# Scaled fields of a CIN layer laid out by element, running sums in buffers of their own

### What is the reference?

```python
for W in (f0, f1, f2):                      # f1, f2: (128 * 39, 128); all float32
    z = einsum('bfd,bgd->bfgd', x0, xk).reshape(b, f * g, d)
    xk = einsum('bpd,pm->bmd', z, W)        # cur; x0 is (1024, 39, 16)
    outs.append(xk)
z = sum(concatenate(outs, axis=1), axis=-1)
h = relu(concatenate([z, dense_ctx], 1) @ W_top1 + b_top1)
y = relu(h @ W_top2 + b_top2) @ W_top3
```

### What was edited?

`scaled_x` is laid out as [128, 128 elements, 27 places] in place of [128, 27 places, 128 elements]. A reduction's places now lie side by side (12 or 15 floats of a row of 27), and ScalarE writes a field's 128 values 27 floats (108 bytes) apart. VectorE's two running sums have buffers of their own, `sum_a` and `sum_b`, stored without gaps; the last step of each goes to its place in `scaled_x`. The first product of a tile into a running sum now waits for the last steps of the tile before, and no longer for its last reduction. What is computed, the order of the instructions and their number stay.

```diff
@@ -205,7 +206,8 @@
         cur0_low = sb("cur0_low", [P, 2, GN], F32R)
 
         x_col = sb("x_col", [P, QG, JT, FC])
-        scaled_x = sb("scaled_x", [P, PLACES, M])
+        sum_a, sum_b = sb("sum_a", [P, M]), sb("sum_b", [P, M])
+        scaled_x = sb("scaled_x", [P, M, PLACES])
         cur1 = sb("cur1", [P, CUR1_RING, M])
 
         x_block = sb("x_block", [P, 2, JT, RB * FC])
@@ -533,7 +535,7 @@
                     act.wait_ge(acc_steps, NST * (t - 1) + (R0 if c == SCALED[0] else R1))
                 where = bank(t, c)
                 for i, f in enumerate(CH_F[c]):
-                    ins = act.activation(scaled_x[:, PLACE[c] + i, :], where[:, i * M:(i + 1) * M], ACT.Copy,
+                    ins = act.activation(scaled_x[:, :, PLACE[c] + i], where[:, i * M:(i + 1) * M], ACT.Copy,
                                          scale=x_col[:, t // JT % QG, t % JT, f:f + 1])
                 ins.then_inc(scaled, 1)
 
@@ -670,19 +672,20 @@
                 q, j = t // JT % QG, t % JT
                 dve.wait_ge(y_filled, CH * t + c + 1)
                 for i, f in enumerate(CH_F[c]):
-                    acc = scaled_x[:, SUM_A + i % 2, :]
+                    acc = (sum_a, sum_b)[i % 2][:]
                     src = bank(t, c)[:, i * M:(i + 1) * M]
                     x = x_col[:, q, j, f:f + 1]
                     if c == FUSED[0] and i < 2:
                         if t:
-                            dve.wait_ge(acc_steps, NST * t)
+                            dve.wait_ge(acc_steps, NST * (t - 1) + R1 - 1)
                         dve.tensor_scalar(acc, src, x, None, ALU.mult).then_inc(acc_steps, 1)
                     else:
                         before = NST * t + FUSE[c] + i - 2
                         if c == FUSED[-1] and i < 2:
                             before -= 1
                         dve.wait_ge(acc_steps, before)
-                        dve.scalar_tensor_tensor(acc, src, x, acc, ALU.mult, ALU.add).then_inc(acc_steps, 1)
+                        to = scaled_x[:, :, SUM_A + i % 2] if c == FUSED[-1] and i else acc
+                        dve.scalar_tensor_tensor(to, src, x, acc, ALU.mult, ALU.add).then_inc(acc_steps, 1)
 
             def tile(t, g, q, j):
                 n0 = NST * t
@@ -694,14 +697,14 @@
                     split_cur0(g + 1)
                 fuse(t, FUSED[2])
                 dve.wait_ge(scaled, NSC * t + NSC // 2)
-                dve.tensor_reduce(scaled_x[:, FIRST_SUM, :], scaled_x[:, 0:HALF, :].rearrange("p s m -> p m s"),
+                dve.tensor_reduce(scaled_x[:, :, FIRST_SUM], scaled_x[:, :, 0:HALF],
                                   AX.X, ALU.add).then_inc(acc_steps, 1)
                 fuse(t, FUSED[3])
                 dve.wait_ge(scaled, NSC * t + NSC)
                 dve.wait_ge(acc_steps, n0 + R1 - 1)
                 if j == 0 and g >= 2:
                     dve.wait_ge(s_filled, S_USE["G", g - 2] + 1)
-                dve.tensor_reduce(cur1[:, t % CUR1_RING, :], scaled_x[:, FIRST_SUM:PLACES, :].rearrange("p s m -> p m s"),
+                dve.tensor_reduce(cur1[:, t % CUR1_RING, :], scaled_x[:, :, FIRST_SUM:PLACES],
                                   AX.X, ALU.add).then_inc(acc_steps, 1)
 
             split_cur0(0)
```

### What does the profiler show before the change?

One profiled execution on the slowest core, in us unless ns is written; L12 is line 12 of the kernel. 1 busy time (PEld: TensorE's weight loads), 2 busy tenths in 40 slices (PEclk: granted clock), 3 DMA queues, 4 the chain that ended last, 5 costly groups with the idle time before them and its releaser, 6 DMA issues. The chain is left out here.

```text
span 1557.8 us, 21409 instructions
## 1 busy us (share of the span) xinstructions
PE 1337.3 (86%) x6680; PEld 1000.4 (64%) x6680; DVE 1385.0 (89%) x2285; ACT 979.4 (63%) x3363; POOL 662.5 (43%) x634
## 2 busy tenths in 40 slices
PE   0488888999898988988899898989989998988887
PEld 0366566667676766766676576767667676766666
DVE  2179999999999999999999999999999999999984
ACT  1056666666666666766666666666767666666663
POOL 7784445543444455443355434444554421222100
PEclk8698999999999999999999999999999999999999
DMA  5260021100311012110211003010121102110000
GB/s 123 65 176 27 12 62 45 45 24 3 91 29 36 18 49 59 31 37 2 69 38 44 25 3 91 27 33 23 48 59 31 37 1 66 36 42 24 1 1 1
DMA packets 51177, 63.60 MB, mean 41 GB/s; under 512 B 13067, under 2 KB 24344, under 8 KB 51019
## 3 DMA queue, kind: packets, MB, share of 16 engines
q1 hardware_dynamic: 34544, 56.08, 11.8%
q0 software_dynamic: 10128, 2.98, 1.8%
q10 hardware_dynamic: 6392, 3.18, 0.8%
HBM read 11.08 MB, written 1.02 MB: 8 GB/s over the span
## 5 line engine op out<-in xcount | busy, mean ns | idle before, releaser
L536 ACT ACTIVATE scaled_x<-Y,x_col 128x128 f32<-128x128 f32 x3072 | 859.5, 378 | 480.5 <-PE Y L841 232.3
L839 PE MATMUL Y<-f_high,cur_high 128*128 128x512 f32 (+1 forms) x1280 | 625.3, 489 | 129.6 <-DVE scaled_x L685 127.5
L685 DVE SCALAR_TENSOR_TENSOR scaled_x<-Y,x_col,scaled_x 128x128 f32<-128x128 f32 x1664 | 459.6, 342 | 56.3 <-PE Y L841 56.0
L425 POOL TENSOR_TENSOR pairs<-shifted,base 117x512 f32<-117x512 f32 x186 | 240.8, 1297 | 630.3 <-PE C L767 628.9
L841 PE MATMUL Y<-f_high,cur_low 128*128 128x512 f32 (+1 forms) x1280 | 508.0, 397 | 0.0
L840 PE MATMUL Y<-f_low,cur_high 128*128 128x512 f32 (+1 forms) x1280 | 507.5, 397 | 0.0
L704 DVE TENSOR_REDUCE cur<-scaled_x 128x128 f32<-128x1920 f32 x128 | 458.1, 3579 | 14.0 <-ACT scaled_x L536 1.1
L839 PEld LDWEIGHTS Y<-f_high,cur_high 128*128 128x128 f32 x1280 | 246.7, 193 | 262.0 <-DVE scaled_x L685 180.7
L697 DVE TENSOR_REDUCE scaled_x<-scaled_x 128x128 f32<-128x1536 f32 x128 | 366.9, 2866 | 0.0
L389 POOL DMA_INDIRECT rows<-in_tbl_dram,ids_sb x312 | 307.6, 986 | 77.6 <-issue 66.2
L840 PEld LDWEIGHTS Y<-f_low,cur_high 128*128 128x128 f32 x1280 | 248.3, 194 | 83.5 <-issue 53.1
(11 more groups left out here) (86 smaller groups left out, 580.9 us busy)
## 6 DMA issues: line engine op xcount, KB each, us to landing
shifted<-x_seq SPq DMA_DIRECT2D x157, 234.0 KB
base<-x_seq SPq DMA_DIRECT2D x95, 78.0 KB
rows<-in_tbl_dram,ids_sb POOLq DMA_INDIRECT x312
shifted<-x_seq SPq DMA_DIRECT2D x31, 156.0 KB
G<-in_L_rec_f_dram ACTq DMA_DIRECT2D x3, 832.0 KB, 12.0
w_sb<-in_W_top_dram SPq DMA_DIRECT2D x1, 768.0 KB, 13.2
f_ext<-in_L_rec_f_dram SPq DMA_DIRECT2D x1, 760.5 KB
w_sb<-in_W_top_dram SPq DMA_DIRECT2D x1, 512.0 KB, 6.7
```

What stands on the lines that cost most here:

```text
L425: pool.tensor_tensor(pairs[0:r, z % RING, :], shift, base[0:r, g % 2, :], ALU.mult)\
L536: ins = act.activation(scaled_x[:, PLACE[c] + i, :], where[:, i * M:(i + 1) * M], ACT.Copy, scale=x_col[:, t // JT % QG, t % JT, f:f + 1])
L685: dve.scalar_tensor_tensor(acc, src, x, acc, ALU.mult, ALU.add).then_inc(acc_steps, 1)
L839: pe.matmul(where, ch, wh, start=True, stop=False)
```

### How long did it take before?

| | before |
|---|---|
| median of 3 runs | 1559.03 us |
| the profiled execution's own time | 1559.51 us |
| its span in the profile | 1557.8 us |
| TensorE matmul busy | 1337.3 us (86%) |
| VectorE busy | 1385.0 us (89%) |
| ScalarE busy | 979.4 us (63%) |
| GpSimd busy | 662.5 us (43%) |
| mean granted TensorE clock | 0.962 |

### What happened to the run time?

Change in run time: -13.8%.

| | before | after |
|---|---|---|
| median | 1558.99 us (4 runs, 1558.47 to 1563.04) | 1344.02 us (4 runs, 1342.32 to 1346.98) |
| profiled execution: own time, span | 1559.51, 1557.8 us | 1342.32, 1340.6 us |
| TensorE, VectorE, ScalarE busy | 1337.3, 1385.0, 979.4 us | 1273.5, 1080.1, 1050.1 us |
| time of a tile (below) | 11.34 us | 9.67 us |

The ratio is 0.8618, 95% interval 0.8596 to 0.864: 215 us, or 13.8%, off. The prediction said 1489 us, 1395 to 1560.

A forecast was written before the change was run, and what follows sets the result against it. The bound was to move from VectorE at 11.3 us a tile to ScalarE at 10.6; with a little waiting, 10.75 us a tile. 0.55 us times 128 is 70 us off, giving 1489 us, range 1395 to 1560.

The forecast's parts named there:

- VectorE bounds the kernel before, and its sums fall by 2.5 us a tile: VectorE, at about 11.3 us a tile, sets the pace; its two sums fall from 3.59 and 2.87 to 2.15 and 1.75 us.
- VectorE at "about 8.6 us": VectorE's time a tile after the change, with 2.5 us a tile taken off its two sums.
- ScalarE stands at 10.6 us a tile: ScalarE's 24 scaled fields, written 108 bytes apart, gain 0.13 us each, 3.1 us a tile, making ScalarE the new bound.
- the other case: ScalarE's spread writes cost nothing; TensorE bounds near 9.8 us a tile and the kernel ends near 1370 us.
- The 16-byte rule: Each access crossing to a new 16-byte line pays, so ScalarE's writes 108 bytes apart pay in full.
- TensorE close below ScalarE: After the change TensorE, busy for 360.68 of 400 us with its stalls, stands close below ScalarE's 10.6 us a tile.
- the bound at 9.8 us a tile if the writes cost nothing: With free spread writes on ScalarE, TensorE sets the pace near 9.8 us a tile; the kernel ends near 1370 us.
- The earlier start of a tile's first products: On VectorE, the next tile's first products no longer wait for the last sum; worth under 0.1 us a tile.
- The dearer case: ScalarE's spread writes cost 0.17 us each; a tile takes 11.6 us with its waits, and the kernel ends at 1597 us.

### Why was the prediction wrong?

**The cause of the outcome.** Reading the places of a sum side by side took VectorE's two sums from 3.59 and 2.87 us to 2.15 and 1.75 us a tile. VectorE had set the pace at 11.34 us a tile; now TensorE does, at 9.67 us. 1.67 us times 127 is 212 of the 217 us that the span fell. The new layout without the separate running sums and the earlier start of a tile took 1430.72 us against 1562.52; the separate sums with the earlier start on the old layout took 1534.42 us. With a third of TensorE's chunk work left out, the kernel before moved by 1.8% and the new one from 1344 to 1221 us.

**VectorE bounds the kernel before, and its sums fall by 2.5 us a tile: right.** The prediction priced them at 2.15 and 1.75 us from a sum of adjacent elements (0.68 us for 512); the profile after has 2.153 and 1.745 us. From these, VectorE at "about 8.6 us" does not add up: 11.3 less 2.5 is 8.8 us. In the new kernel VectorE was busy for 340.68 of 400 us, 8.2 us a tile, below TensorE either way. TensorE's 360.68 busy us in 400 did hold stalls: they are 10.2 us a tile, and the same work took 9.67 us in the new kernel.

**ScalarE stands at 10.6 us a tile: this step failed.** The prediction took the longer write of a scaled field, 0.13 us, and added it 24 times to ScalarE's tile. The length was right: an instruction went from 378 to 506 ns. But ScalarE starts the next instruction before the last one has ended, and a row of 15 took 4.18 us, 0.26 us each, as before the change. In place of 10.6 us ScalarE's busy time in the new kernel was 8.1 us a tile (333.40 of 400 us), with idle time left, so it never became the bound. With VectorE's sums cut short and a third of the chunk matmuls left out, so that ScalarE was busy for 375 of 400 us, the kernel took 1121.98 us with spread writes and 1127.55 us with plain ones; there a spread field took 13 ns more of ScalarE's busy time than a plain one, 0.3 us a tile in place of the 3.1 us that the prediction added. The prediction named the other case itself, that the writes cost nothing, with 1370 us, and left it outside its range; the warning was in the trace of before, where eight of these 378 ns instructions filled 2.20 us, not 3.02. The Trainium skill (Perfetto Trace Analysis, Optimizing Scalar/DVE Operations) says that of the per-instruction overhead that a profile shows, the write-acknowledgement half overlaps with the next instruction. The traces agree that the end of an instruction overlaps: instructions of 378 ns started 260 ns apart, those of 506 ns 262 ns apart. That the longer part of a spread write lies there too is what the runs here add.

**The 16-byte rule.** The Trainium skill (SBUF — State Buffer, on cachelines) says that each access that crosses to a new 16-byte line pays a penalty, and the prediction read it as the full price for a step of 108 bytes. The trace agrees in each instruction's length: 1.0 ns an element more on ScalarE (128 ns for 128). ScalarE's pace shows hardly any of it.

**TensorE close below ScalarE, and the bound at 9.8 us a tile if the writes cost nothing: nearly right.** It is the bound, at 9.67 us. The prediction gave no working for the 9.8 us. Of the 26 us between 1370 and 1344, 0.13 us times 128 is 17 us, the prediction's base of 11.3 in place of 11.34 us a tile is 5 us, and the end after the last sum is 4 us shorter.

**The earlier start of a tile's first products is worth under 0.1 us a tile: too little, and probably without effect in the end.** On the old layout the separate running sums with the earlier start brought 28 us, 0.19 us a tile; the idle time in the trace (0.11 us) left out the overlap that a wait for the engine's own last instruction forgoes. In the new kernel VectorE is idle for 59 of 400 us, so this gain should not be on the path there; no run took it alone out of the new kernel.

**What the prediction left out:** the separate running sums have a second use. Running sums kept in the spread layout make a product step take 0.38 us in place of 0.26; on the new layout the kernel needs 1430.72 us with them (and without the earlier start) and 1344.02 us with separate ones.

**The dearer case, 1597 us.** Its tile of 11.6 us "with its waits" is 7.5 and 24 times 0.17 us, with nothing in it for waits.

### What carries over to other kernels?

Price an instruction in a row by the distance between starts, (length of the row - length of the last) / (count - 1), and not by its duration in the profile: a part that grows only at the end of each instruction may cost next to nothing. Lay a buffer out for the engine that bounds the kernel and for its reads, and keep operands that are read and written again and again, such as running sums, out of a spread layout. When the bound engine is relieved, find the next one from its work without stalls, since that caps the gain: here VectorE lost 2.4 us of busy time a tile ((1385.0 - 1080.1) / 128), and TensorE let 1.67 through.

### What did the runs show of the hardware?

- A VectorE sum takes 1.88 ns more for each further element where each is 512 bytes from the last ((3587 - 2865) / 384), and 1.06 ns where 12 or 15 lie side by side ((2153 - 1745) / 384). The Trainium skill (Vector Engine (DVE) Microarchitecture Reference, Measured stream behaviour on trn2) gives, for another operation, 1.054 ns for contiguous streams and 1.73 where one source hops 4 KiB on every element. The traces agree with the first; the sum before, with its hops of 512 bytes, was a little slower than the second. Side by side, the 128 last sums lay within 2152 to 2154 ns; 512 bytes apart, within 3365 to 3661.
- With a write step of 108 bytes a 128-element instruction was longer by 128 ns on ScalarE (378 to 506; 434 to 520 in the kernels with the sums cut short) and by 109 to 124 ns on VectorE (343 to 452 and 467), while the distance between starts went from 0.25 to 0.26 us on ScalarE (rows of 20 and 24) and from 0.26 to 0.28 us on VectorE.
- Whether longer spread writes of this step would show in ScalarE's pace was not tried. An estimate from the trace of before: its copies of 320 elements with a step of 512 bytes started up to 0.59 us apart (727.12 and 727.71 us), and a row of two took 1.38 us with the last at 0.81, 0.57 us apart. That is 1.8 ns an element with the fixed part in it. If a step of 108 bytes costs what 512 do, 128 elements would be 0.23 us, just below the 0.26 us at which the fields follow one another anyway, and longer rows of elements would be above it.
